# A freed PSUM bank for the variance, and the product with V ahead of the scores, in the transformer layers of a fused four-block kernel

## The chip, the cores and the metric

The kernel runs on one core of a Trainium2 chip, as one launch. The metric is the device time of that launch in microseconds (us). Five engines take part: TensorE (PE; its weight loads are listed apart as PEld), VectorE (DVE), ScalarE (ACT), GpSimd (POOL) and SyncE (SP), which issues the transfers. Each engine runs its own instructions in program order, and they meet only through semaphores.

## The reference

The input is 16 sequences of 512 tokens with 256 channels. Four blocks follow each other: an RWKV layer, a gated MLP, a state-space scan, and two transformer layers (l = 0 and 1). The change touches only the transformer layers:

```python
def _layer(x, ...):
    h = shift_token(x)                       # half of the channels come from the token before
    q, k, v = split(h @ wqkv, 3)             # 8 heads of 64
    q, k = rotary_xpos(l2norm(q) * qs, l2norm(k) * ksc)
    o = local_attention(q, k, v)             # windows of 128 tokens, each sees itself and the one before
    x = x + o @ wo
    h = shift_token(x)
    h = (h - mean(h)) / sqrt(var(h) + 1e-05) * lg + lb
    a, g = split(h @ w1 + b1, 2)
    return x + (a * gelu(g)) @ w2 + b2
```

## The kernel before

A layer works through 16 batches (sequences). A batch is cut into 8 **ticks**, two for each window of 128 tokens (half of the heads in each). All engines run the same list of ticks, written out by hand in `tick` once for each engine; the order in which an engine's instructions stand in `tick` is the order in which it runs them. Work of three batches overlaps: in one tick the projections of a new batch run, the attention of that batch some ticks later, and the output product, normalisation and MLP of the batch before it. The number `d` (0 to 7) of the tick is counted from the start of the MLP part (`MLP_AT = 11` ticks behind the projections); the text speaks of "tick d0" to "tick d7". In time they follow as d0, d1, ..., d7, d0 of the next batch. `rel` is the batch whose MLP runs, `old` the one before it, whose last MLP product (w2) still runs in d1 to d3.

The attention of a tick is a ring over three engines. TensorE computes the **scores** (L1337) into the two S banks; VectorE takes the masked maximum (L1675); ScalarE the exponentials (L1542); VectorE divides (L1760); TensorE transposes the probabilities (`turn_probs`, L1348) into the same S banks; VectorE copies them out (`tprob`, L1785). The **product with V** (`attend`, L1363) reads that copy one tick later. Both the scores of tick n and the product with V of tick n - 1's probabilities wait for the same `tprob`. In the first two ticks of a batch (d0 and d1) the scores have half the columns, since the first window has none before it; the product with V that goes with them, one tick later, is half as long in d1 and d2.

Ticks are of two kinds. In d0, d2, d4 and d6 VectorE also does the sums of squares of q and k, the low part of the attention output (`ol`, L1751) and the two rotary products (`sin`, `cos`, L1704), all of it between the maximum and `tprob`; TensorE closes the tick with one projection (V; in d0 it stands near the start). In d1, d3, d5 and d7 VectorE scales q and k (`rot`, L1737), TensorE transposes them (`turn_qk`, L1325) and closes the tick with two projections (q and k, L1303).

Banks 6 and 7 of PSUM are shared by all products outside the attention (L1400 and the channel sums, L1425). `bank` says which product has which bank, `order` in which order they come, and `bank_free` derives from the two whom each one waits for: the reader of the product that had the bank before. `mean` and `var` are channel sums by a product with ones. `residual2` (VectorE, L1690) reads `w20` and `w21`, the two halves of the w2 product; for `w20` it stands in tick d2 behind the rotary products and ahead of `tprob`, and signals `z2`. The variance's Ln and Exp (ACT, L1609, L1611), the normalisation (POOL, L1830) and the rotary sum (POOL, L1864) follow `var` in that tick.

Of the kernel before, what the change touches and what calls it, by code (L numbers as in the profile page):

```python
# [18 lines left out]
CH = C // P  # L19
# [53 lines left out]
def build(nc, ins, out):  # L73
    with ExitStack() as ctx:
# [27 lines left out]
        transformer_layer(nc, sem, ins, 0, z_mid, x_mid, z_next)  # L102
        next_stage()
        transformer_layer(nc, sem, ins, 1, z_next, x_mid, out)


# [1041 lines left out]
def transformer_layer(nc, sem, ins, l, z_dram, x_dram, out):  # L1148

    last_layer = l == DEPTH - 1  # L1150
    with ExitStack() as ctx:
# [21 lines left out]
        for name, n in sizes.items():  # L1173
# [29 lines left out]
        TURN_QK, SCORES, ATTEND, MLP_AT = 2, 3, 4, 11  # L1203
        PASSES = ((0, 0), (0, 1), (1, 0))

        bank = dict(wo0=6, wo1=7, mean=6, w20=7, w21=6, var=7, g0=6, g1=7, g2=6, mean2=7, a0=7, a1=6, var2=7, a2=7,
                    g3=6, g4=7, x5=6, a3=7, a4=6)
        order = ["wo0", "wo1", "mean", "w20", "var", "w21", "g0", "g1", "g2"] + ["mean2"] * last_layer + \
            ["a0", "a1"] + ["var2"] * last_layer + ["a2", "g3", "g4", "x5", "a3", "a4"]
# [8 lines left out]
        G = {k: sem(f"tr{l}_" + k) for k in names}  # L1218
# [12 lines left out]
        def wait(eng, s, value):  # L1231

            if not (isinstance(value, int) and value <= 0):
                eng.wait_ge(s, value)

        def nth(i, per_phase, rel, j):

            return i * (2 * per_phase) + (per_phase * rel + j + 1)
# [15 lines left out]
        def behind(a, t, lag):  # L1254

            return a + (t - lag) // TICKS, (t - lag) % TICKS
# [41 lines left out]
        def _(pe):  # L1298
# [18 lines left out]
            def project_v(i, rel, w):  # L1317
                wait(pe, G["vcopy"], nth(i, NWIN, rel, w - 1))
                project(rel, w, V_BANK).then_inc(G["v"], 1)
# [32 lines left out]
            def attend(i, rel, g):  # L1352
                w, half = g // 2, g % 2
                first = 0 if w else 1
                pe.wait_ge(G["tprob"], nth(i, TICKS, rel, g))
                if half == 0:
                    wait(pe, G["ol"], nth(i, NWIN, rel, w - 1))
                for k in range(2):
                    b = 2 * half + k
                    for blk in range(first, 2):  # L1360
                        for e in range(2):
                            head = 2 * b + e
                            last = nc.tensor.matmul(ps[e * DH:(e + 1) * DH, O_BANK, b * WIN:(b + 1) * WIN],  # L1363
                                                    V[:, w - 1 + blk, head * DH:(head + 1) * DH],
                                                    tprob[:, 2 * e + k, blk * WIN:(blk + 1) * WIN],
                                                    start=blk == first, stop=blk == 1, skip_group_check=True)
                if half == 1:
                    last.then_inc(G["o"], 1)
# [35 lines left out]
            def out_product(i, rel, h):  # L1404
                if h == 0:
                    pe.wait_ge(G["ol"], nth(i, NWIN, rel, NWIN - 1))
                split_product(bank[f"wo{h}"], P, Wo, h * P, ohl, OB).then_inc(G["wo"], 1)
# [16 lines left out]
            def channel_sum(name, rows):  # L1424
                nc.tensor.matmul(ps[:, bank[name]], ones[:], rows, start=True, stop=True).then_inc(G[name], 1)  # L1425

            def tick(i, a, t, live):
                w = t // 2
                rel, d = behind(a, t, MLP_AT)
                old = rel - 1  # L1430
                rq, gq = behind(a, t, TURN_QK)
                rs, gs = behind(a, t, SCORES)
                ra, ga = behind(a, t, ATTEND)

                def free(name):
                    if live(rel):
                        bank_free(i, rel, name)
                    elif name in ("w20", "w21", "mean2", "var2"):
                        bank_free_alone(i, old, name)

                def bank_free_alone(i, old, name):
                    if name in ("w20", "w21"):
                        wait(pe, G["hidf"], nth(i, HID_B, old, HID_B - 1))
                    elif name == "mean2":
                        wait(pe, G["z2"], nth(i, CH, old, 1))
                    else:
                        wait(pe, G["cen2"], nth(i, 1, old, 0))

                if live(rs):
                    scores(i, rs, gs)  # L1450
                if live(ra):
                    attend(i, ra, ga)

                if d == 0 and live(a):
                    project_v(i, a, w)
                if d == 0 and live(rel):
                    free("wo0")
                    out_product(i, rel, 0)
                if d == 1 and live(old):
                    free("w20")  # L1460
                    back(i, old, 0, (0,))
                if d == 1 and live(rel):
                    pe.wait_ge(G["zsum"], nth(i, 1, rel, 0))
                    free("mean")
                    channel_sum("mean", zsum)
                if d == 2 and live(old):
                    back(i, old, 0, (1, 2))
                if d == 2 and live(rel):
                    pe.wait_ge(G["csum"], nth(i, 1, rel, 0))
                    if live(old):  # L1470
                        pe.wait_ge(G["z2"], nth(i, CH, old, 0))
                    channel_sum("var", csq[:, 0])
                if d == 3 and live(old):
                    free("w21")
                    back(i, old, 1, (0, 1))
                if d in (4, 5, 6, 7) and live(rel):
                    for name in {4: ("g0", "g1", "g2"), 5: ("a0", "a1"), 6: ("a2", "g3", "g4", "x5"), 7: ("a3",)}[d]:
                        free(name)
                        hidden(i, rel, name)
                if t % 2 == 0 and live(rq):  # L1480
                    turn_qk(i, rq, gq // 2)

                if live(rs):
                    turn_probs(i, rs, gs)

                if d == 0 and live(rel):
                    free("wo1")
                    out_product(i, rel, 1)
                if d == 3 and live(old):
                    back(i, old, 1, (2,))  # L1490
                if last_layer and d == 4 and live(old):
                    pe.wait_ge(G["zsum2"], nth(i, 1, old, 0))
                    free("mean2")
                    channel_sum("mean2", xo[:, 0])
                if last_layer and d == 5 and live(old):
                    pe.wait_ge(G["csum2"], nth(i, 1, old, 0))
                    free("var2")
                    channel_sum("var2", xo[:, 0])
                if d == 7 and live(rel):
                    free("a4")  # L1500
                    hidden(i, rel, "a4")
                if t % 2 == 0 and live(a):
                    project_qk(i, a, w)
                if t % 2 == 1 and d != 0 and live(a):
                    project_v(i, a, w)
# [453 lines left out]
```

## Time and profile before

| | us |
|---|---|
| median of 3 runs | 6282.54 (6279.98 to 6282.55) |
| profiled execution, its own time | 6276.34 |
| its span, first to last instruction | 6274.6 |
| where the two transformer layers' scores start and end in it | 3238.1 to 6168.4 |

The profiled execution is 6.2 us under the median; its time lies 1.7 us over its span. The transformer layers are thus the second half of the time. A "wait" row names the waiting engine and line, the one waited for, the total, how often and the longest. In a timeline row stand start, duration, engine, line and operation; in brackets how long the engine was idle before it, and who ended that. A matmul in 32-bit float is two rows' worth of instructions, so the 4 score matmuls of a tick appear as x8 and the 8 products with V as x16.

### The profile page before, as it was taken

The page shows a single profiled execution, that of the slowest core. Times are in us where ns is not written, and L with a number is a line of the kernel's source. Part 1 is how long each engine was busy: PE and PEld are TensorE (multiplying, and loading weights), DVE is VectorE, ACT ScalarE, POOL GpSimd, SP SyncE. Part 2 cuts the span into 40 slices and gives each one's busy share as a digit, 9 for nine tenths or more (in the row PEclk, how much of TensorE's full clock was granted, in tenths as well). Part 3 has the DMA queues.
Part 4 walks back from the last instruction along what each step waited for, and adds up shares of the span by engine and source line. Part 5 has one row for each costly group of instructions (what it writes and reads, how often), then busy time and mean ns, then how long its engine had stood idle before and what let it go on. Part 6 is the DMA issues. An engine that isn't in the chain of part 4 may idle for free. (4 is left out here: it accounts for less than half of the span.)

```text
span 6274.6 us, 65600 instructions
## 1 busy us (share of the span) xinstructions
PE 4980.8 (79%) x21952; PEld 3267.5 (52%) x21952; DVE 4299.4 (69%) x6544; ACT 3098.8 (49%) x5738; POOL 2053.0 (33%) x1092
## 2 busy tenths in 40 slices
PE   6899887888666666766648898888875988888886
PEld 4666664666322222222226666666654666666664
DVE  6888862222599999999946676667645766666673
ACT  4555543333344444444425566556643665565554
POOL 0222221222244544544512332323321333333333
PEclk8999998999878888888869999999987999999998
DMA  1000002000000000000010000000000000000000
GB/s 46 31 30 24 27 21 76 0 0 0 2 7 13 10 10 13 10 10 13 10 50 11 11 13 13 15 11 15 11 33 21 14 14 18 21 18 18 18 18 21
DMA packets 31734, 112.38 MB, mean 18 GB/s; under 512 B 4752, under 2 KB 5712, under 8 KB 30544
## 3 DMA queue, kind: packets, MB, share of 16 engines
q1 hardware_dynamic: 31440, 108.71, 4.8%
q8 instruction: 154, 2.52, 0.2%
q14 instruction: 140, 1.15, 0.1%
HBM read 66.75 MB, written 41.94 MB: 17 GB/s over the span
## 5 line engine op out<-in xcount | busy, mean ns | idle before, releaser
L1137 POOL TENSOR_TENSOR mb_hc<-mb_h,mb_crow 128x1024 f32<-128x1024 f32 x256 | 646.5, 2528 | 813.3 <-DVE mb_h L1104 733.3
L1675 DVE CUSTOM_DVE_ANT_0 tr_work<-tr_ps,tr_mask 128x256 f32<-128x256 f32 (+1 forms) x1024 | 337.8, 386 | 537.8 <-issue 537.0
L865 PE MATMUL mb_ps<-mb_hc,mb_ident 128*128 128x512 f32 x1024 | 570.9, 688 | 153.0 <-POOL mb_hc L1137 153.0
L1104 DVE TENSOR_TENSOR_SCAN mb_h<-mb_abar,mb_bel 128x1024 f32<-128x1024 f32 x256 | 678.2, 2649 | 4.7
L1542 ACT ACTIVATE tr_work<-tr_work,tr_nmax 128x256 f32<-128x256 f32 (+1 forms) x1024 | 480.8, 471 | 303.0 <-DVE tr_nmax L1675 301.5
L1864 POOL TENSOR_TENSOR tr_work<-tr_work 128x512 f32<-128x512 f32 x256 | 321.6, 1279 | 724.5 <-DVE tr_work L1704 724.5
L943 ACT ACTIVATE mb_abar<-mb_delta,mb_a 128x512 f32<-128x512 f32 x256 | 184.8, 722 | 566.3 <-DVE mb_h L1104 340.5
L865 PEld LDWEIGHTS mb_ps<-mb_hc,mb_ident 128*128 128x128 f32 x1024 | 216.1, 216 | 388.0 <-POOL mb_hc L1137 203.7
L563 POOL TENSOR_TENSOR rw_k2l<-rw_k2f,rw_k2h 128x1024 fp32r<-128x1024 f32 x64 | 168.2, 2630 | 737.6 <-ACT rw_k2h L352 737.6
L1785 DVE COPY tr_work<-tr_ps 128x1024 f32<-128x1024 f32 (+1 forms) x256 | 277.4, 1084 | 171.3 <-PE tr_ps L1348 171.1
L1807 POOL TENSOR_TENSOR tr_hidl<-tr_work,tr_hidh 128x512 fp32r<-128x512 f32 x192 | 246.2, 1296 | 442.4 <-ACT tr_hidh L1571 437.7
L1097 DVE TENSOR_TENSOR mb_bel<-mb_du,mb_ps 128x1024 f32<-128x1024 f32 x256 | 306.2, 1196 | 100.5 <-PE mb_ps L853 99.8
L1348 PE MATMUL tr_ps<-tr_ident,tr_work 128*128 128x128 f32 x1792 | 278.2, 302 | 95.4 <-DVE tr_work L1760 94.7
L1303 PE MATMUL tr_ps<-tr_wh,tr_zh 128*128 128x512 f32 x768 | 283.9, 452 | 84.1 <-POOL tr_zl L1799 84.1
L1760 DVE TENSOR_SCALAR tr_work<-tr_work,tr_rinv 128x256 f32<-128x256 f32 (+1 forms) x1024 | 337.3, 392 | 9.0
L1348 PEld LDWEIGHTS tr_ps<-tr_ident,tr_work 128*128 128x128 f32 x1792 | 230.1, 156 | 172.5 <-DVE tr_work L1760 128.4
L1704 DVE TENSOR_TENSOR tr_work<-tr_ps,tr_rope 128x1024 f32<-128x1024 f32 x256 | 300.4, 1214 | 0.0
L1534 ACT ACTIVATE tr_work<-tr_ps 128x1024 f32<-128x1024 f32 x128 | 131.3, 1026 | 337.9 <-PE tr_ps L1303 337.9
L1337 PE MATMUL tr_ps<-tr_kT,tr_qT 64*128 64x256 f32 (+1 forms) x2048 | 269.4, 381 | 34.6 <-DVE tr_work L1785 19.1
L853 PE MATMUL mb_ps<-mb_rows,mb_pick 96*128 96x512 bf16 x512 | 183.8, 424 | 134.0 <-ACT mb_crow L998 86.4
L1400 PE MATMUL tr_ps<-tr_h2h,tr_wh 128*128 128x512 f32 (+1 forms) x704 | 247.3, 433 | 22.2 <-POOL tr_h2l L1834 9.9
L1363 PE MATMUL tr_ps<-tr_work 128*64 128x128 f32 x3584 | 254.3, 281 | 0.0
(270 smaller groups left out, 12255.2 us busy)
## 6 DMA issues: line engine op xcount, KB each, us to landing
rw_xin<-x_dram SPq DMA_DIRECT2D x16, 512.0 KB, 3.5
rw_xo<-x_dram SPq DMA_DIRECT2D x16, 512.0 KB, 3.5
x_rw<-rw_xo SPq DMA_DIRECT2D x16, 512.0 KB, 2.6
X<-x_rw SPq DMA_DIRECT2D x16, 512.0 KB, 3.2
x_mid<-X SPq DMA_DIRECT2D x16, 512.0 KB, 2.6
z_mid<-mb_z SPq DMA_DIRECT2D x16, 512.0 KB, 2.6
tr_zin<-z_mid SPq DMA_DIRECT2D x16, 512.0 KB, 3.3
z_next<-tr_zf SPq DMA_DIRECT2D x16, 512.0 KB, 3.1
```

The lines of the kernel that those rows point to most:

```text
L865: last = nc.tensor.matmul(ps[:, ACC_BANK + h], ident[:], hc[st % DEEP][:, h], start=st == 0, stop=st == N - 1)
L1097: nc.vector.tensor_tensor(bel[st % 2][:], du[:], ps[:, B_BANK + st % 2:B_BANK + st % 2 + 1] .broadcast_to([P, CH, T]), ALU.mult).then_inc( ...
L1104: nc.vector.tensor_tensor_scan(hst[st % DEEP][:].rearrange("p h t -> p (h t)"), abar[st % 2][:].rearrange("p h t -> p (h t)"), bel[st % 2] ...
L1137: nc.gpsimd.tensor_tensor(hc[st % DEEP][:], hst[st % DEEP][:], crow[st % DEEP][:].unsqueeze(1).broadcast_to([P, CH, T]), ALU.mult).then_in ...
L1303: last = nc.tensor.matmul(ps[:, b], zhl[zp][:, h, tok:tok + WIN], Wqkv[wp][:, h, b * INNER:(b + 1) * INNER], start=n == 0 and h == 0, stop ...
L1348: last = nc.tensor.transpose(ps[:, S_BANK + e, at:at + WIN], prob[:, 2 * e + k, blk * WIN:(blk + 1) * WIN], ident[:])
L1542: last = nc.scalar.activation(prob[:, n, first:], prob[:, n, first:], ACT.Exp, scale=-1.0, bias=nmax[:, n:n + 1], accum_out=rsum[:, n:n + 1])
L1675: nc.vector.tensor_tensor_reduce(prob[:, n, first:], both_banks[:, n, first:], mask[:, first:], -1.0, 3.0e38, ALU.add, ALU.min, nmax[:, n: ...
L1704: return nc.vector.tensor_tensor(to.rearrange("p a (h d) -> p a h d", d=DH), ps[:, Q_BANK:Q_BANK + 2].rearrange("p a (h d) -> p a h d", d=DH),
L1760: last = nc.vector.tensor_scalar(prob[:, n, first:], prob[:, n, first:], rinv[:, n:n + 1], None, ALU.mult)
L1785: nc.vector.tensor_copy(tprob[:, :, first:], both_banks[:, :, first:]).then_inc(G["tprob"], 1)
L1864: last = nc.gpsimd.tensor_tensor(dst[:, :, e], dst[:, :, e], src[:, :, 1 - e], ALU.add)
```

## The change

Two things. First, `var` gets bank 6 and `w21` bank 7 (they had 7 and 6). The variance then follows `mean` in bank 6 and no longer `w20` in bank 7; the explicit wait for `z2` ahead of it goes, and its general rule (`mean` must have been read) takes its place. `w21` follows `w20` in bank 7 and waits for the `z2` of `w20`. Second, in every tick `attend` is issued ahead of `scores`.

```diff
-        bank = dict(wo0=6, wo1=7, mean=6, w20=7, w21=6, var=7, g0=6, g1=7, g2=6, mean2=7, a0=7, a1=6, var2=7, a2=7,
+        bank = dict(wo0=6, wo1=7, mean=6, w20=7, w21=7, var=6, g0=6, g1=7, g2=6, mean2=7, a0=7, a1=6, var2=7, a2=7,
...
                 def bank_free_alone(i, old, name):
-                    if name in ("w20", "w21"):
+                    if name == "w20":
                         wait(pe, G["hidf"], nth(i, HID_B, old, HID_B - 1))
+                    elif name == "w21":
+                        wait(pe, G["z2"], nth(i, CH, old, 0))
...
+                if live(ra):
+                    attend(i, ra, ga)
                 if live(rs):
                     scores(i, rs, gs)
-                if live(ra):
-                    attend(i, ra, ga)
...
                 if d == 2 and live(rel):
                     pe.wait_ge(G["csum"], nth(i, 1, rel, 0))
-                    if live(old):
-                        pe.wait_ge(G["z2"], nth(i, CH, old, 0))
+                    free("var")
                     channel_sum("var", csq[:, 0])
```

TensorE's order in tick d2 shows both parts. The names in brackets are semaphores under the first name that their number had in the program: rw_o is `tprob`, rw_dn is the copy of k, rw_sqr is `csum`, rw_mean_b is `z2`, rw_hid is `cen` (the reading of `mean`), rw_rwh is `pn`, the divided probabilities. Before:

```order
L1337 MATMUL tr_ps<-tr_kT,tr_qT 128x256 [waits rw_o,rw_dn]
L1337 MATMUL tr_ps<-tr_kT,tr_qT 128x256 x3
L1363 MATMUL tr_ps<-tr_work 64x128 [waits rw_o]
L1363 MATMUL tr_ps<-tr_work 64x128 x3
L1400 MATMUL tr_ps<-tr_hidl,tr_wh 128x512 x6
L1400 MATMUL tr_ps<-tr_hidh,tr_wl 128x512 x6
L1425 MATMUL tr_ps<-tr_work,tr_ones 128x512 [waits rw_mean_b,rw_sqr]
L1348 MATMUL tr_ps<-tr_ident,tr_work 128x128 [waits rw_rwh]
```

Of the change:

```order
L1363 MATMUL tr_ps<-tr_work 64x128 [waits rw_o]
L1363 MATMUL tr_ps<-tr_work 64x128 x3
L1337 MATMUL tr_ps<-tr_kT,tr_qT 128x256 [waits rw_o,rw_dn]
L1337 MATMUL tr_ps<-tr_kT,tr_qT 128x256 x3
L1400 MATMUL tr_ps<-tr_hidl,tr_wh 128x512 x6
L1400 MATMUL tr_ps<-tr_hidh,tr_wl 128x512 x6
L1425 MATMUL tr_ps<-tr_work,tr_ones 128x512 [waits rw_hid,rw_sqr]
L1348 MATMUL tr_ps<-tr_ident,tr_work 128x128 [waits rw_rwh]
```

The four half-size products with V moved ahead of the scores, and the variance's product (L1425) waits for `cen` where it waited for `z2`. The same piece in tick d6, where TensorE goes on to the MLP's input products (rw_var_n says that the bank's reader is done). Before:

```order
L1337 MATMUL tr_ps<-tr_kT,tr_qT 128x256 [waits rw_o,rw_dn]
L1337 MATMUL tr_ps<-tr_kT,tr_qT 128x256 x3
L1363 MATMUL tr_ps<-tr_work 64x128 [waits rw_o]
L1363 MATMUL tr_ps<-tr_work 64x128 x7
L1400 MATMUL tr_ps<-tr_h2h,tr_wh 128x512 [waits rw_var_n]
```

Of the change:

```order
L1363 MATMUL tr_ps<-tr_work 64x128 [waits rw_o]
L1363 MATMUL tr_ps<-tr_work 64x128 x7
L1337 MATMUL tr_ps<-tr_kT,tr_qT 128x256 [waits rw_o,rw_dn]
L1337 MATMUL tr_ps<-tr_kT,tr_qT 128x256 x3
L1400 MATMUL tr_ps<-tr_h2h,tr_wh 128x512 [waits rw_var_n]
```

All eight products with V stand ahead of the four score matmuls, and what follows them is as it was. The other engines keep their order in every tick, and SP's list is the same.

## Rows read from the trace of the kernel before

**Rows 1.** Busy time of each engine in two steady stretches, one for each layer.

```profile
3300.00:4640.00 1340.00, 1184.15 (x7039) 889.93 (x7040) 922.09 (x2353) 771.10 (x1800) 405.62 (x285) 0.97 0.04 12
4830.00:6130.00 1300.00, 1150.55 (x6722) 851.26 (x6721) 895.07 (x2256) 758.25 (x1752) 476.30 (x325) 0.97 0.05 17
```

The columns are length, busy us of PE, PEld, DVE, ACT and POOL, granted clock of TensorE, DMA share, GB/s.

**Rows 2.** Waits of TensorE, 3280 to 6130: total us, times, longest.

```profile
PE tr_ps L1425 <- DVE tr_zf L1690: 127.4, 28, 4.6
PE tr_ps L1348 <- DVE tr_work L1760: 84.7, 68, 4.5
PE tr_ps L1325 <- DVE tr_work L1737: 50.6, 39, 7.4
```

**Rows 3.** Timeline of TensorE over one batch of layer 1, ticks d7 to d6.

```profile
5074.65 1.13 PE L1337 MATMUL tr_ps<-tr_kT,tr_qT 64*128 64x256 f32 x8
5075.71 1.09 PE L1363 MATMUL tr_ps<-tr_work 128*64 128x128 f32 x16
...
5079.39 1.09 PE L1325 MATMUL tr_ps<-tr_ident,tr_work 128*128 128x128 f32 x8 [0.96 <-DVE tr_work L1737]
5081.62 1.09 PE L1348 MATMUL tr_ps<-tr_ident,tr_work 128*128 128x128 f32 x8 [1.13 <-DVE tr_work L1760]
...
5086.86 0.71 PE L1337 MATMUL tr_ps<-tr_kT,tr_qT 64*128 64x128 f32 x8
...
5091.02 1.17 PE L1400 MATMUL tr_ps<-tr_oh,tr_wh 128*128 128x512 f32 x4 [0.83 <-DVE tr_ol L1751]
...
5097.58 0.71 PE L1337 MATMUL tr_ps<-tr_kT,tr_qT 64*128 64x128 f32 x8
...
5105.43 1.13 PE L1337 MATMUL tr_ps<-tr_kT,tr_qT 64*128 64x256 f32 x8
5106.49 0.66 PE L1363 MATMUL tr_ps<-tr_work 128*64 128x128 f32 x8
...
5114.61 2.07 PE L1425 MATMUL tr_ps<-tr_work,tr_ones 128*128 128x512 f32 x2 [4.50 <-DVE tr_zf L1690]
...
5119.44 1.14 PE L1337 MATMUL tr_ps<-tr_kT,tr_qT 64*128 64x256 f32 x8
...
5130.80 1.13 PE L1337 MATMUL tr_ps<-tr_kT,tr_qT 64*128 64x256 f32 x8
...
5140.77 1.13 PE L1337 MATMUL tr_ps<-tr_kT,tr_qT 64*128 64x256 f32 x8
...
5149.89 1.13 PE L1425 MATMUL tr_ps<-tr_xo,tr_ones 128*128 128x512 f32 x2 [1.20 <-POOL tr_xo L1842]
...
5153.75 1.13 PE L1337 MATMUL tr_ps<-tr_kT,tr_qT 64*128 64x256 f32 x8
```

**Rows 4.** Timeline of VectorE in ticks d6 and d2 of the same stretch.

```profile
5065.61 0.42 DVE L1675 CUSTOM_DVE_ANT_0 tr_work<-tr_ps,tr_mask 128x256 f32<-128x256 f32 x1 [5.02 <-issue]
...
5073.29 1.21 DVE L1785 COPY tr_work<-tr_ps 128x1024 f32<-128x1024 f32 x1
...
5111.54 2.35 DVE L1704 TENSOR_TENSOR tr_work<-tr_ps,tr_rope 128x1024 f32<-128x1024 f32 x2
5113.81 0.74 DVE L1690 SCALAR_TENSOR_TENSOR tr_zf<-tr_ps,tr_par,tr_zf 128x512 f32<-128x512 f32 x1
```

**Rows 5.** Tick d2 of layer 1's first MLP batch (no `old`): two successive scores on TensorE.

```profile
4846.80 1.14 PE L1337 MATMUL tr_ps<-tr_kT,tr_qT 64*128 64x256 f32 x8
...
4856.53 1.14 PE L1337 MATMUL tr_ps<-tr_kT,tr_qT 64*128 64x256 f32 x8 [0.98 <-DVE tr_work L1785]
```

**Rows 6.** Tick d2 of another batch of layer 1: two successive scores.

```profile
5286.84 1.13 PE L1337 MATMUL tr_ps<-tr_kT,tr_qT 64*128 64x256 f32 x8
...
5302.11 1.13 PE L1337 MATMUL tr_ps<-tr_kT,tr_qT 64*128 64x256 f32 x8
```

**Rows 7.** ScalarE in tick d7: the first exponential (its engine busy up to it).

```profile
5078.10 0.51 ACT L1542 ACTIVATE tr_work<-tr_work,tr_nmax 128x256 f32<-128x256 f32 x1
```

**Rows 8.** GpSimd and VectorE side by side in tick d1.

```profile
5098.86 1.08 POOL L1824 TENSOR_TENSOR tr_work<-tr_zf 128x512 f32<-128x512 f32 x1
...
5099.19 1.84 DVE L1737 TENSOR_TENSOR tr_work<-tr_work,tr_ss 128x1024 f32<-128x1024 f32 x1
```

## The prediction

> **What bounds the kernel now.** I read the busy time first, then TensorE's waits, then one batch instruction by instruction on TensorE, VectorE, ScalarE and GpSimd. In the steady part of both transformer layers TensorE is busy 88% (1184.15 of 1340, 1150.55 of 1300) and VectorE 69%, at a granted clock of 0.97 [rows 1]. So TensorE is nearly the bound, and what can be won there is its waits. The list of those waits has one at the top: the variance's product waits for `residual2` of `w20`, 28 times and 127.4 us, 4.55 us each [rows 2]. After it come the transposes of the probabilities, which wait for the division (84.7 us), and those of q and k, which wait for `rot` (50.6 us) [rows 2]: two waits on work that follows from the scores of the same tick.
>
> The batch shows where a tick begins. From scores to scores it takes 12.21 (d7), 10.72 (d0), 7.85 (d1), 14.01 (d2), 11.36 (d3), 9.97 (d4) and 12.98 us (d5) [rows 3]. The product with V runs 1.09 us, half of it 0.66; from its first row to the next product it is some 1.05 and 0.6 (an estimate: in d7 1.09 of busy time less an overlap as between 5074.65 + 1.13 and 5075.71). Before, it lies in the time in which VectorE takes the maximum, where TensorE would otherwise run on with the MLP products or wait.
>
> **What the freed bank gives (tick d2).** In d2 TensorE waits 4.50 us for `residual2`, which VectorE does only after both rotary products (5111.54 + 2.35, then 0.74 up to 5114.55) [rows 3, 4]. Nothing of the attention needs that: the divided probabilities are there when the rotary products begin, at 5111.5. With the wait gone TensorE does the variance in the gap, transposes the probabilities at about 5111.6, and VectorE can copy them out right behind `residual2`. What is late next is VectorE's own chain: maximum, sums, division, rotary products, `residual2`, `tprob`. The trace has this tick without the wait. In the first MLP batch of layer 1 there is no `old`, so no `z2` to wait for and no `residual2`; from scores to scores it takes 9.73 us, and the next scores wait 0.98 us for `tprob`: VectorE ends it [rows 5]. To that come `residual2`, 0.74, and the half product with V which now stands ahead of the scores, 0.6: 11.07 us.
>
> Before, this tick takes 14.01 in one batch and 15.27 in another [rows 3, 6]. The two do the same work; they differ in how long TensorE runs at the lower of its two clock levels (1.2 instead of 2.4 GHz) after the wait: the pair of rows of the variance takes 2.07 us right behind the 4.50 us of idling [rows 3]. So the gain is 2.9 to 4.2 us a batch; I take the middle, **3.6**. `w21` takes over the wait for `z2`, but it is issued in d3, behind scores that wait for a `tprob` that VectorE makes after `residual2`: it costs nothing. If that cover failed it would cost TensorE the 0.74 of `residual2`. The variance's Ln and Exp and the normalisation start some 3 us earlier and free nothing that was waited for elsewhere.
>
> **What the moved product costs.** Both products wait for the same `tprob`, so the product with V begins no earlier than the scores did, and the scores begin 1.05 us later (0.6 in d1 and d2, the latter counted above). TensorE's own work in a tick is unchanged. So the cost is nothing where TensorE reaches the transposes after their input is there, and the whole 1.05 where VectorE's or ScalarE's chain from the scores ends the tick.
>
> - d6 and d7: in d6 VectorE works without a gap from the maximum at 5065.61 to the end of `tprob` at 5074.50, and the scores follow 0.15 us later [rows 3, 4]: no slack, +1.0. In d7 TensorE waits 0.96 for `rot` and 1.13 for the division [rows 3]; `rot` comes 2 us later, so its wait grows by 1.0. But the division waited for exponentials that ScalarE began only at 5078.10, 3.45 us after the scores, since it was busy until then [rows 7]; that gives back the 1.0 that came from d6. Together +1.05 (between 0 and 2.1).
> - d0: TensorE waits 0.83 for `ol` [rows 3], which follows ScalarE's copy, which stands behind the exponentials. +1.0 (0 to 1.05).
> - d1: `rot` takes 1.84 us where it meets a GpSimd operation that ends at 5099.94 [rows 8]; begun 0.6 later it meets 0.15 us of it instead of 0.75. So its end hardly moves: +0.1 (0 to 0.6). The Trainium skill ("SBUF — State Buffer", "SBUF: two separate sides") says that a VectorE operation with two SBUF inputs and a GpSimd one lock each other out for a whole instruction; the 1.84 us agree, and by the rule alone `rot` would end where it ends now and d1 cost nothing.
> - d3: 4 products of w21 still lie ahead of the transposes, and the tick is TensorE's own work with little to spare: +0.4 (0 to 1.05).
> - d4 and d5: d4 is VectorE's chain again, but d5 is then held by ScalarE's gelu of d4 and, in layer 1, by the second variance, for which TensorE waits 1.20 us for GpSimd [rows 3]; both hang on the MLP products, which are not moved. What d4 loses, d5 mostly has to spare: +0.2 (0 to 2.1).
>
> Sum of a full batch: 1.05 + 1.0 + 0.1 + 0.4 + 0.2 - 3.6 = -0.85 us. There are 14 such batches in a layer, 28 in all: -24. The first two batches of a layer have no wait for `z2` but pay for the moved product; with no or half an MLP to hide it I take 9 us a layer (6 to 12: eight ticks at 0.5 to 1, seven at 0.3 to 0.6): +18. And TensorE's clock: the one long wait goes, but the waits in d7 (0.96 and 1.13, then about 2.0 and 0.35) and d0 (0.83, then 1.85) grow. A further spell at the lower level costs 1.26 us (15.27 - 14.01); I take one in every second batch, +18 (0 to 70). Total: -24 + 18 + 18 = **+12 us** on 6276.3, and with the 6.2 us by which the median of the runs lies above the profiled execution, **6295 us**.
>
> On idling the Trainium skill ("TensorE: Matmul & The Clock Gate", "Part 1: The HAM clock gate") says that "the default state is throttled, and activity releases the throttle". Here the 2.07 us behind 4.50 us of idling agree. By the rule each longer wait of the changed kernel is a place where the clock may fall, which is the third rival's mechanism.
>
> **The rivals.** A difference of 0.2%, some 12.5 us, is about what a measurement of this kernel can tell from no change.
>
> 1. *The moved product is mostly hidden.* For it: TensorE's busy 88%, and waits on the scores' chain in all of 135 us over 28 to 30 batches [rows 2], 4.7 us a batch, which shows slack in the other ticks. Against it: d6 shows none. If only d0 and half of the rest cost anything, a batch gains 3.6 - 1.6 = 2.0: -56, and +9 at the start: 6235. If nothing costs, the gain of d2 is 3.6 + 0.6 and 28 batches give -118: 6165.
> 2. *No tick hides it.* Six ticks at 1.05 and one at 0.6 cost 6.9, a batch loses 3.3: +92, +18 at the start, 6393. For it: each tick is a ring in which the scores lie. It decides as soon as the seven ticks together cost more than 3.6 a batch.
> 3. *The clock.* The sum is as forecast, but the longer waits of d7 and d0 each bring a spell at the lower level in every batch: 2 x 1.26 x 28 = 70 in place of 18: 6347. Against it: the transposes behind the 0.96 and the 1.13 us take 1.09 us both, so neither of these waits has brought the clock down in this batch [rows 3].
> 4. *The bank does nothing*, because something else of d2 ends as late: then only the costs stay, 2.75 + 0.6 a batch, +94 + 18 + 18: 6413. The 9.73 us [rows 5] speak against it.
>
> **How the numbers follow.** The forecast, the two parts nearly cancelling, has 0.47 (own range 6265 to 6330); rival 1 0.26, rival 2 0.12, rival 3 0.12, rival 4 0.03. Rivals 1 and 2 to 4 reach from 6165 to 6413; leaving out a tenth at each end gives 6215 to 6370. Faster by over 0.2%: rival 1 and 0.03 of the forecast, 0.29. Within: 0.25, all from the forecast, which lies on its edge. Slower: 0.19 of it and rivals 2 to 4, 0.46.
>
> **What would show it.** Tick d2 from scores to scores at about 11.1, ended by `tprob`; no row of the variance that waits for `residual2`; no 2.07 us behind it. d6 some 0.9 us longer than now, d0 at 11.7, d1 near 7.9, d7 near 12.3, with TensorE's wait for `rot` in d7 near 2 us and for `ol` in d0 near 1.85. VectorE's wait ahead of the maximum longer by about 1 us a tick where TensorE begins it. I am wrong if d6 or d0 stay at their lengths (rival 1), if d3, d4 and d5 each grow by 1 us (rival 2), or if the granted clock falls below 0.97 (rival 3).

## The result, and the profile after

The changed kernel takes 6341.0 us, the median of 4 runs (6333.56 to 6342.73), against 6281.26 us for the kernel before on the same chip (4 runs). The ratio is 1.0093 with an interval of 1.0076 to 1.0111: slower by 60 us, where the forecast was 12 us slower than the median that it started from. The profiled execution took 6342.73 us with a span of 6340.9 us, 66.3 us more than the 6274.6 us of before.

The two steady stretches first, one for each layer (columns as in [rows 1]).

```profile
3300.00:4680.00 1380.00, 1190.35 (x7108) 889.44 (x7108) 921.79 (x2361) 775.60 (x1809) 419.33 (x288) 0.97 0.04 12
4880.00:6190.00 1310.00, 1134.72 (x6600) 834.22 (x6599) 885.85 (x2202) 747.40 (x1721) 469.63 (x321) 0.97 0.05 17
```

TensorE is busy 86% and 87% in place of 88% [rows 1], at the same mean granted clock of 0.97. So the 60 us are neither more work nor, on balance, a lower clock: they are waits. TensorE's waits between 3280 and 6190 (total us, times, longest):

```profile
PE tr_ps L1348 <- DVE tr_work L1761: 107.9, 122, 5.1
PE tr_ps L1325 <- DVE tr_work L1738: 107.7, 54, 7.4
PE tr_ps L1363 <- DVE tr_work L1786: 56.1, 44, 2.2
PE tr_ps L1400 <- ACT tr_work L1560: 31.3, 29, 1.1
```

The row that stood at the top before, the variance behind `residual2` with 127.4 us [rows 2], is gone. In its place the wait for `rot` has doubled (50.6 to 107.7), the one for the division has grown (84.7 to 107.9), and there is a row that had no counterpart: an MLP product (L1400) waits 29 times, 31.3 us in all, for a copy on ScalarE (L1560, the **gate copy**, which takes a gate product out of PSUM for the gelu).

One batch of layer 1 on TensorE, from d7 to the start of d6. A tick now begins with its product with V (L1363).

```profile
5501.56 1.09 PE L1325 MATMUL tr_ps<-tr_ident,tr_work 128*128 128x128 f32 x8 [2.00 <-DVE tr_work L1738]
...
5513.19 1.67 PE L1400 MATMUL tr_ps<-tr_oh,tr_wh 128*128 128x512 f32 x4 [1.79 <-DVE tr_ol L1752]
...
5528.80 0.66 PE L1363 MATMUL tr_ps<-tr_work 128*64 128x128 f32 x8
...
5533.33 1.02 PE L1425 MATMUL tr_ps<-tr_work,tr_ones 128*128 128x512 f32 x2
...
5539.70 1.09 PE L1363 MATMUL tr_ps<-tr_work 128*64 128x128 f32 x16 [1.57 <-DVE tr_work L1786]
...
5551.10 1.09 PE L1363 MATMUL tr_ps<-tr_work 128*64 128x128 f32 x16
...
5557.31 0.73 PE L1400 MATMUL tr_ps<-tr_h2h,tr_wh 128*128 128x512 f32 x2 [1.08 <-ACT tr_work L1560]
...
5562.08 1.09 PE L1363 MATMUL tr_ps<-tr_work 128*64 128x128 f32 x16
...
5568.88 1.09 PE L1325 MATMUL tr_ps<-tr_ident,tr_work 128*128 128x128 f32 x8 [1.58 <-DVE tr_work L1738]
...
5573.00 1.12 PE L1425 MATMUL tr_ps<-tr_xo,tr_ones 128*128 128x512 f32 x2 [1.76 <-POOL tr_xo L1843]
...
5576.84 1.09 PE L1363 MATMUL tr_ps<-tr_work 128*64 128x128 f32 x16
```

In d2 (5528.80 to 5539.70) the variance follows the products ahead of it without a wait and takes 1.02 us in place of 2.07 [rows 3]; `tprob` ends the tick. In d7 and d0 the waits for `rot` and for `ol` are 2.00 and 1.79 us, where they were 0.96 and 0.83 [rows 3]. The two places that the forecast had not seen are in d4, at 5557.31, and in d5, at 5568.88 and 5573.00.

To read the trace by ticks I took, for each, the time from its first product of the attention (scores before, product with V after) to that of the next, as a mean over the third to the fifteenth batch of a layer:

| tick | layer 0 before | after | layer 1 before | after | change | forecast |
|---|---|---|---|---|---|---|
| d0 | 10.72 | 12.18 | 10.72 | 11.98 | +1.46, +1.26 | +1.0 |
| d1 | 7.88 | 7.94 | 7.88 | 7.94 | +0.06, +0.06 | +0.1 |
| d2 | 14.52 | 10.89 | 14.72 | 10.89 | -3.63, -3.83 | -3.6 |
| d3 | 11.10 | 11.39 | 11.10 | 11.40 | +0.29, +0.30 | +0.4 |
| d4 and d5 | 20.93 | 22.58 | 24.01 | 26.55 | +1.65, +2.54 | +0.2 |
| d6 and d7 | 22.85 | 23.99 | 22.50 | 24.26 | +1.14, +1.76 | +1.05 |
| first two batches | 159.7 | 170.3 | 157.4 | 172.5 | +10.6, +15.1 | +9, +9 |

The rows of ticks add up to +0.97 us a batch in layer 0 and +2.09 in layer 1; 13 batches of each and the first two make 12.6 + 27.2 + 10.6 + 15.1 = 65.5 of the 66.3 us. The forecast had -0.85 a batch, and a term of its own for the clock.

### The profile page after: what moved, and what is told of

Same layout as the page of the kernel before. It is cut to its first block and busy times, and to the rows that moved or that the text cites. A ratio compares the mean times of both kernels' runs of the same rounds, so it can differ in the third digit from the quotient of the medians.

```text
span 6340.9 us, 65622 instructions
## 1 busy us (share of the span) xinstructions
PE 4980.3 (79%) x21952; PEld 3252.4 (51%) x21952; DVE 4303.3 (68%) x6544; ACT 3093.9 (49%) x5738; POOL 2059.7 (32%) x1092
## 5 line engine op out<-in xcount | busy, mean ns | idle before, releaser
L1400 PE MATMUL tr_ps<-tr_h2h,tr_wh 128*128 128x512 f32 (+1 forms) x704 | 253.2, 442 | 73.2 <-ACT tr_work L1560 32.4
L1363 PE MATMUL tr_ps<-tr_work 128*64 128x128 f32 x3584 | 254.3, 281 | 65.9 <-DVE tr_work L1786 61.2
L1363 PEld LDWEIGHTS tr_ps<-tr_work 128*64 128x64 f32 x3584 | 191.9, 137 | 165.5 <-DVE tr_work L1786 93.4
```

The lines of the kernel that those rows point to most:

```text
L1400: last = nc.tensor.matmul(ps[0:m, to], w[wp][:, b, cols:cols + m], rows[rp][:, b], start=n == 0 and b == 0, stop=n == 2 and b == blocks - 1)
```

## The experiments

**One half at a time: the bank alone.** The scores stand ahead of the product with V again, and bank 6 stays. This tells whether the bank's gain is what d2 was said to give, apart from the order.

```diff
+                if live(rs):
+                    scores(i, rs, gs)
                 if live(ra):
                     attend(i, ra, ga)
-                if live(rs):
-                    scores(i, rs, gs)
```

> Only the banks of the change; the scores stay ahead of the product with V. Theory (the bank pays, the order costs): tick d2 falls to 9.73 + 0.74 = 10.5 us from scores to scores, a gain of 3.5 to 4.8 us a batch over 28 batches, no other tick changes: 6165 us (6145 to 6185). Rival (the bank does nothing, something else of d2 ends as late): 6281 us and d2 still above 13.5 us.

Measured: 6153.57 us (6150.31 to 6159.0), ratio 0.9794 (0.9778 to 0.9811). That is 127 us faster than before. The tick d2 is 10.41 us in both layers, and all other ticks are as before to 0.3 us. TensorE in one such d2:

```profile
5392.78 1.13 PE L1337 MATMUL tr_ps<-tr_kT,tr_qT 64*128 64x256 f32 x8
...
5397.31 1.02 PE L1425 MATMUL tr_ps<-tr_work,tr_ones 128*128 128x512 f32 x2
...
5403.19 1.14 PE L1337 MATMUL tr_ps<-tr_kT,tr_qT 64*128 64x256 f32 x8 [1.64 <-DVE tr_work L1786]
```

and VectorE in the same tick:

```profile
5398.90 2.35 DVE L1705 TENSOR_TENSOR tr_work<-tr_ps,tr_rope 128x1024 f32<-128x1024 f32 x2
5401.16 0.75 DVE L1691 SCALAR_TENSOR_TENSOR tr_zf<-tr_ps,tr_par,tr_zf 128x512 f32<-128x512 f32 x1
5401.82 1.22 DVE L1786 COPY tr_work<-tr_ps 128x1024 f32<-128x1024 f32 x1
```

The variance has no wait, and VectorE runs without a gap from the rotary products over `residual2` to `tprob`, for which the scores then wait 1.64 us. The bank is worth what the forecast said, and the whole loss comes from the order.

**The order alone.** The kernel before, with the product with V ahead of the scores.

```diff
-                if live(rs):
-                    scores(i, rs, gs)
                 if live(ra):
                     attend(i, ra, ga)
+                if live(rs):
+                    scores(i, rs, gs)
```

> Only the order of the change; the banks stay, so the variance still waits for residual2. Theory (the two parts add up): the whole change costs 60 us; without the bank's 117 us it costs about 177, 6458 us (6430 to 6480), with d2 at about 15 us and the other ticks as in the whole change. Rival (the order costs little and the bank's gain is what was lost): 6300 us or less.

Measured: 6482.22 us (6475.27 to 6487.01), ratio 1.0317 (1.0298 to 1.0335): 202 us slower, 2 us above the upper end of what was expected. The halves add up to -127 + 202 = +75 where both together give +60. Of the 15 us between, some 10 are in d2: the order lengthens it by 0.8 us here (15.37 and 15.53 in place of 14.52 and 14.72) and by 0.48 beside the freed bank (10.89 in place of 10.41). The rest was not traced to one place. TensorE in d2 of this run:

```profile
5635.29 2.07 PE L1425 MATMUL tr_ps<-tr_work,tr_ones 128*128 128x512 f32 x2 [5.09 <-DVE tr_zf L1690]
5637.16 1.91 PE L1348 MATMUL tr_ps<-tr_ident,tr_work 128*128 128x128 f32 x8
```

With the variance still behind `residual2`, the later scores lengthen the wait from 4.50 to 5.09 us, and the transposes behind it run at the lower clock for longer (1.91 us, granted clock 0.50 from 5635.3 to 5639; 1.56 us at 5116.47 in the kernel before, and 1.09 where the clock is up). That cost falls away with the bank.

**Which ticks: d4 and d5 with the scores first.** The changed kernel, but in the two ticks that the forecast had as nearly free the old order stands.

```diff
+                if live(rs) and d in (4, 5):
+                    scores(i, rs, gs)
                 if live(ra):
                     attend(i, ra, ga)
-                if live(rs):
+                if live(rs) and d not in (4, 5):
                     scores(i, rs, gs)
```

> The whole change, but in ticks d4 and d5 the scores stand ahead of the product with V again. Theory (d4 and d5 are the mis-sized term: they grew by 1.65 us a batch in layer 0 and 2.5 in layer 1): they fall back to about 20.6 and 23 us in sum, 28 batches give -58: 6283 us (6265 to 6300). Rival (the excess comes from the clock and from all ticks): these ticks fall by no more than 1.05 us each where VectorE ends them, 6310 us or more.

Measured: 6290.68 us (6283.5 to 6300.32, 10 runs), ratio 1.0021 (1.0011 to 1.003). d4 is 10.09 and 10.17 us, d5 10.89 and 13.40, all within 0.3 of before, and 50 us of the 60 are back. The order in these two ticks is where the kernel lost most of what the forecast missed.

**One of the two each time.** The same edit with `d == 4` alone, then with `d == 5` alone, to tell whether the two ticks pay for one reason or for two.

```diff
+                if live(rs) and d == 4:
+                    scores(i, rs, gs)
                 if live(ra):
                     attend(i, ra, ga)
-                if live(rs):
+                if live(rs) and d != 4:
                     scores(i, rs, gs)
```

> The whole change, but in tick d4 the scores stand ahead of the product with V. Theory (d4 loses its 1 us, and d5 its own share because rot begins behind GpSimd's subtraction for z): d4 falls to 9.75 and 9.97 us, the rows of rot in d5 stay at 3 us, TensorE still waits over 1 us for it; 28 batches at 1.0: 6313 us (6303 to 6323). Rival (d5's share hangs on the gate copies of d4 alone): d4 and d5 both fall back, 6290 us or less, with rot at 1.22 us.

> The whole change, but in tick d5 the scores stand ahead of the product with V. Theory (rot and the subtraction meet only when the scores of d5 are late): rot takes 1.22 us in every d5, TensorE no longer waits for it there, d4 stays at 10.7 and 11.0 us; 28 batches gain 0.7 (layer 0) and 1.5 (layer 1): 6310 us (6298 to 6322). Rival (the meeting comes from the gate chain, which d4 moves): rot stays at 3 us and the time within 10 us of 6341.

Measured with d4 restored: 6310.37 us (6307.44 to 6326.37), ratio 1.0054 (1.0034 to 1.0073); with d5 restored: 6310.61 us (6305.25 to 6312.06), ratio 1.0049 (1.0034 to 1.0065). Each gives back 31 or 30 us of 6341, together 61, where both at once gave 50: two costs that overlap little.

The first is in d4. Of TensorE's waits over the whole run the row for the gate copy is there with d5 restored, and there is none like it where d4 is restored:

```profile
PE tr_ps L1400 <- ACT tr_work L1562: 32.6, 30, 1.1
```

Where it comes from is seen on ScalarE in d4 of the changed kernel, in the batch shown above,

```profile
5553.77 0.51 ACT L1543 ACTIVATE tr_work<-tr_work,tr_nmax 128x256 f32<-128x256 f32 x1 [1.54 <-DVE tr_nmax L1676]
...
5556.59 1.25 ACT L1560 ACTIVATE tr_work<-tr_ps,tr_par 128x512 f32<-128x512 f32 x2
...
5561.05 1.06 ACT L1565 ACTIVATE tr_work<-tr_work 128x1024 f32<-128x1024 f32 x1
```

and in d4 of the kernel before:

```profile
5132.45 0.51 ACT L1542 ACTIVATE tr_work<-tr_work,tr_nmax 128x256 f32<-128x256 f32 x1 [0.52 <-DVE tr_nmax L1675]
...
5139.73 1.06 ACT L1564 ACTIVATE tr_work<-tr_work 128x1024 f32<-128x1024 f32 x1
```

ScalarE's list has the exponentials ahead of the gate copies, and the exponentials wait for the maximum of the scores: 1.54 us in place of 0.52. The third MLP product of the tick, `g2`, has bank 6 after `g0`, so it can't begin until the gate copy of `g0` has emptied it. On TensorE of the kernel before it began without a wait:

```profile
5136.00 0.73 PE L1400 MATMUL tr_ps<-tr_h2h,tr_wh 128*128 128x512 f32 x2
```

So the scores' delay reaches the MLP products through ScalarE's order and a shared bank, and with them the gelu (L1565, before L1564): it starts 9.95 us into d4 (5561.05 - 5551.10) where it started 8.93 us into it (5139.73 - 5130.80 [rows 3]).

But this wait isn't what makes d4 itself longer. In layer 0 TensorE still reaches the end of d4 too early and waits there for `tprob`. VectorE and TensorE in one d4 of the changed kernel:

```profile
3457.04 0.42 DVE L1676 CUSTOM_DVE_ANT_0 tr_work<-tr_ps,tr_mask 128x256 f32<-128x256 f32 x1 [4.14 <-issue]
...
3464.22 1.22 DVE L1786 COPY tr_work<-tr_ps 128x1024 f32<-128x1024 f32 x1
...
3465.50 1.09 PE L1363 MATMUL tr_ps<-tr_work 128*64 128x128 f32 x16 [0.50 <-DVE tr_work L1786]
```

VectorE's chain from the maximum to the end of `tprob` takes 8.40 us (3457.04 to 3465.44), as in every d4 of both kernels. It begins later because the scores do, and the next product follows its end by 0.05 to 0.13 us in 9 of layer 0's 13 batches: it ends the tick. With `g2` on time TensorE would only wait longer for `tprob` there. In layer 1, where TensorE has the second mean to do as well, `tprob` ends 0.36 us ahead of the next tick (5560.50 + 1.22, 5562.08), so at most some 0.3 us a batch of d4 can be the bank's there.

The second is in d5, and plainest in layer 1. A layer's input z is held as a rounded high part, which ScalarE makes, and a low part, the rest, which GpSimd makes by a subtraction once for each batch, in d5. This subtraction and VectorE's `rot`, with d4 restored:

```profile
5546.09 3.16 DVE L1740 TENSOR_TENSOR tr_work<-tr_work,tr_ss 128x1024 f32<-128x1024 f32 x1
...
5545.99 2.18 POOL L1802 TENSOR_TENSOR tr_zl<-tr_zin,tr_zh 128x1024 fp32r<-128x1024 f32 x1 [2.30 <-ACT tr_zh L1526]
```

and with d5 restored:

```profile
5539.96 1.22 DVE L1740 TENSOR_TENSOR tr_work<-tr_work,tr_ss 128x1024 f32<-128x1024 f32 x1
...
5540.87 2.35 POOL L1802 TENSOR_TENSOR tr_zl<-tr_zin,tr_zh 128x1024 fp32r<-128x1024 f32 x1 [2.31 <-ACT tr_zh L1526]
```

With the scores first, `rot` begins 0.91 us ahead of the subtraction and takes 1.22 us; otherwise it begins 0.10 us behind it and takes 3.16. The mean of `rot` in d5 is 1.37 us in layer 0 and 1.68 in layer 1 before, 1.43 and 3.11 in the changed kernel; in layer 1 it is 2.98 with d4 restored and 1.61 with d5 restored.

**The meeting with `rot` put off.** The order of the change, but GpSimd waits for `rot` before its subtraction.

```diff
+                rq, gq = behind(a, t, TURN_QK)
                 if t == 0 and live(a):
+                    if live(rq):
+                        pool.wait_ge(G["rot"], nth(i, NWIN, rq, gq // 2))
                     split_z(i, a)
```

> The whole change, but in tick d5 GpSimd's subtraction for the low part of z waits until VectorE has done rot. Theory (in d5 rot meets this subtraction, which now begins 0.1 us ahead of it, and takes 3.15 us in place of 1.22): rot takes 1.22 us again, TensorE's wait for it in d5 falls from 1.58 us to below 0.3, and 28 batches gain 1.0 to 1.6 us each, -28 to -45: 6305 us (6290 to 6320). Rival (d5 is late because of the exponentials, which hang on the gate copies of d4): rot is short again but the division is not earlier, under 0.3 us a batch, 6335 us.

Measured: 6351.89 us (6347.01 to 6354.81), ratio 1.0113 (1.0096 to 1.013). This missed: it was to be faster than the changed kernel, by the theory, and is 11 us slower. The meeting with `rot` is gone, as meant (1.22 us in both layers' d5), but not the price. VectorE, GpSimd and TensorE in one d5 of layer 1:

```profile
5576.57 1.22 DVE L1738 TENSOR_TENSOR tr_work<-tr_work,tr_ss 128x1024 f32<-128x1024 f32 x1
...
5578.60 2.46 DVE L1761 TENSOR_SCALAR tr_work<-tr_work,tr_rinv 128x256 f32<-128x256 f32 x4
...
5577.96 2.17 POOL L1800 TENSOR_TENSOR tr_zl<-tr_zin,tr_zh 128x1024 fp32r<-128x1024 f32 x1 [3.80 <-DVE tr_work L1738]
...
5581.12 1.70 PE L1348 MATMUL tr_ps<-tr_ident,tr_work 128*128 128x128 f32 x8 [2.04 <-DVE tr_work L1761]
```

The subtraction now lies on the division, whose 4 operations take 2.46 us in place of 1.14; the transposes wait 2.04 us for them and then take 1.70 us, in part at the lower clock (granted 0.59 from 5581.1 to 5583). Layer 1's d5 does get shorter, 14.02 against 15.52, but layer 0's gets longer, 12.78 against 11.54: there the 4 divisions take 2.45 us in the mean, against 1.65 in the changed kernel and 1.22 before. So the theory had one half of the meeting only. In layer 0 the changed kernel meets too, with the division in place of `rot`, as VectorE and GpSimd show in one d5:

```profile
3469.09 1.22 DVE L1738 TENSOR_TENSOR tr_work<-tr_work,tr_ss 128x1024 f32<-128x1024 f32 x1
...
3471.42 1.87 DVE L1761 TENSOR_SCALAR tr_work<-tr_work,tr_rinv 128x256 f32<-128x256 f32 x4
...
3469.29 3.07 POOL L1800 TENSOR_TENSOR tr_zl<-tr_zin,tr_zh 128x1024 fp32r<-128x1024 f32 x1 [2.33 <-ACT tr_zh L1524]
```

`rot` is there 0.20 us ahead of the subtraction, which therefore ends only at 3472.36, in the middle of the divisions; in 9 of 13 batches they take 1.86 us or more.

**The subtraction made short, after and before.** To take the meeting away without moving anything, GpSimd's subtraction covers 32 of 512 columns once the first batches of a layer are through; the low part of z is left out in the others. The same edit in the kernel before is the control.

```diff
-                nc.gpsimd.tensor_tensor(zhl[1][:, :, 1:T + 1], zin[rel % 2][:], zhl[0][:, :, 1:T + 1].bitcast(F32),
+                n = T if isinstance(i, int) and i < 2 else 32
+                nc.gpsimd.tensor_tensor(zhl[1][:, :, 1:n + 1], zin[rel % 2][:, :, 0:n],
+                                        zhl[0][:, :, 1:n + 1].bitcast(F32),
                                         ALU.subtract).then_inc(G["zl"], 1)
```

> The changed kernel with its full order, but GpSimd's subtraction for z covers 32 of the 512 columns in all batches after the first four; it leaves out the low part of z in the other columns, so that the operation is short and can hardly meet VectorE. Theory (in d5 the later rot and division run into this subtraction: rot takes 3.11 us in layer 1, the division 1.65 us in place of 1.22 in layer 0): rot and the division go back to 1.22 and 1.14 us in both layers' d5, layer 0's d5 falls from 11.54 to about 11.0, layer 1's from 15.52 to 13.5 to 14.2, and the kernel takes about 6311 us (6295 to 6325). The waits of d4 (the gate copy) stay, d4 near 11.0. Rival (the meeting is only a symptom, d5 is longer because the exponentials are later): d5 stays within 0.3 us and the time at 6330 to 6345.

> The kernel before with the same short subtraction (32 of 512 columns, the low part of z left out in the others), as a control for the run with the full order. Theory: before, the subtraction hardly meets rot (1.37 and 1.68 us) and the division (1.22 and 1.15), so little is to be won: 6275 us (6262 to 6283), d5 10.6 and 13.2 to 13.7. The difference between the two kernels with the short subtraction is then 36 us (25 to 45) in place of 60. Rival: the subtraction costs as much here, both fall alike, and the difference stays at 55 to 65.

Measured: 6313.92 us (6312.08 to 6317.63), ratio 1.006 (1.0042 to 1.0078), with the order of the change, and 6271.94 us (6264.9 to 6283.14), ratio 0.9994 (0.9984 to 1.0004), with that of before. The first stands 38 us over the kernel before in the same set of runs (6276.34 us), where the change stood 60 over it: it wins some 22 us from the short subtraction. The second wins nothing that can be told. The distance between the two falls from 60 to 42 us, inside what the theory had. The short operation beside VectorE in one d5 of layer 1 with the changed order:

```profile
5551.10 0.31 POOL L1801 TENSOR_TENSOR tr_zl<-tr_zin,tr_zh 128x64 fp32r<-128x64 f32 x1 [2.27 <-ACT tr_zh L1524]
...
5553.23 1.14 DVE L1761 TENSOR_SCALAR tr_work<-tr_work,tr_rinv 128x256 f32<-128x256 f32 x4
```

`rot` falls to 1.22 and 1.41 us in the mean and the divisions to 1.20 and 1.14. d5 takes 10.80 us in layer 0 and 13.26 in layer 1, where the control has 10.68 and 13.99: without the meeting the order costs d5 nearly nothing. d4 stays at 11.05 and 11.22 us, where the control has 9.97 and 10.16, and the wait for the gate copy with it (32.6 us), so d4's cost doesn't hang on the subtraction.

**A better version.** With the bank alone, `residual2` of `w20` still stands ahead of `tprob` on VectorE, for which TensorE waits. Since the variance no longer needs it there, it can go behind.

```diff
-                if d == 2 and live(old):
-                    residual2(i, old, 0)
...
-                if d == 3 and live(old):
-                    residual2(i, old, 1)
+                if d in (2, 3) and live(old):
+                    residual2(i, old, d - 2)
```

> The banks of the change with the scores ahead, and VectorE does the residual of w20 behind the copy of the turned probabilities, no longer ahead of it. Theory (once the variance no longer waits, VectorE's chain ends d2, and the residual's 0.74 us is part of it): d2 falls from 10.41 to about 9.7 us and, with 28 batches at 0.7, the time is 20 us under that of the banks alone: 6134 us (6128 to 6145). Rival (TensorE ends d2, or the product of w21 in d3 now waits for this residual): 6150 us or more.

Measured: 6136.49 us (6125.27 to 6146.35), ratio 0.9767 (0.9753 to 0.9781), the fastest of all: 17 us under the bank alone, with d2 at 9.74 us. VectorE and TensorE at the end of one d2:

```profile
5391.16 1.22 DVE L1784 COPY tr_work<-tr_ps 128x1024 f32<-128x1024 f32 x1
5392.29 0.75 DVE L1691 SCALAR_TENSOR_TENSOR tr_zf<-tr_ps,tr_par,tr_zf 128x512 f32<-128x512 f32 x1
...
5392.52 1.13 PE L1337 MATMUL tr_ps<-tr_kT,tr_qT 64*128 64x256 f32 x8 [1.00 <-DVE tr_work L1784]
```

`residual2` now runs beside the scores, and the wait for `tprob` is 1.00 us in place of 1.64.

## Why the prediction had the sign and missed the size

6341 us lies inside the whole range (6215 to 6370), but outside that of the likeliest case (6265 to 6330): the profiled execution was to be 12 us longer and is 66. That the sign came out is partly luck. A full batch was to gain 0.85 us and loses 0.97 and 2.09; the forecast was a loss only by the two terms of +18, and the one for the clock was a guess of one spell in every second batch.

- **d2 (-3.6): right.** It measured -3.63 and -3.83, the tick is 10.89 us where 11.07 was worked out, and `tprob` ends it. The bank alone gave 127 us, where the forecast's gain without the product's cost, 28 times 4.2 us, is 118. The reading from layer 1's first MLP batch, a batch in which the wait was missing, held.
- **`w21`'s new wait at nothing: right.** The waits of the changed kernel have no row for it.
- **d1 (+0.1), d3 (+0.4): right.** +0.06 and +0.3. In d1 `rot` takes 1.28 to 1.30 us in the mean where it took 1.84, since begun later it meets less of the GpSimd operation.
- **d6 and d7 (+1.05): right in layer 0** with +1.14, of which d6 has 0.95 and d7 0.19. In layer 1 it is +1.76, and the rest is the clock, below.
- **d0 (+1.0): right as a wait, short as a time.** Where the clock stays up d0 takes 11.60 us in place of 10.72, +0.88. In 10 of 26 batches there is now a spell at the lower level, which there was in none before, and d0 takes 12.86.
- **d4 and d5 (+0.2): the step that failed.** The forecast had d4 lose its time on VectorE's chain and d5 mostly spare it, since the gelu and the second variance "hang on the MLP products, which are not moved". d4 did lose it, by that chain (+0.89 and +0.71). But d5 gave nothing back: the two together measured +1.65 and +2.54, 2.1 in the mean, the upper end of the term's own range. The 1.9 us too little are 53 us over 28 batches, about all of the 54 us that the forecast was short by; what else it had too low and too high nearly cancels. The three runs with restored ticks show that it is here (31 us back with d4 restored, 30 with d5, 50 with both). Two parts of the step were wrong. The products are moved: `g2` waits for its bank behind ScalarE's later exponentials, so the gelu starts 1.02 us later in d4, along with the tick's end. And in d5 `rot` in layer 1 and the division in layer 0 are pushed into GpSimd's subtraction (with the subtraction short, the distance to the control is 18 us less). With that meeting gone, d4 and d5 together cost 0.33 us more than in the control in layer 1, near the forecast, but 1.19 in layer 0.
- **First two batches (+9 a layer): too low** at +10.6 and +15.1. In the first batch's d6, the second batch's d2 and, in layer 1, its d3 there is more time at the lower clock than before; most other ticks of the second batch grow by 0.2 to 1.0 us each, as those of full batches do. No run took these two batches apart.
- **The clock (+18): the right size in the sum of what it added, but not as it was told.** A spell costs 1.26 us in d0 (12.86 - 11.60), as taken. New ones stand in d0 (10 of 26 batches), d7 (12 in place of 5) and layer 1's d5. But the time at the lower level between the layers' first and last scores fell from 304 to 263 us, since d2 of a full batch no longer has any, where it had 4.5 to 5.0 us in the mean. That gain is inside d2's -3.6.

Of the rivals, the first (mostly hidden) and the fourth (the bank does nothing) are excluded by the two halves. The fourth's sum is what the order costs by itself, and with 202 us measured against some 130 worked out (94 + 18 + 18) it shows the same term too small. The second (no tick hides it) is right for d4, d5, d6 and d0, wrong for d1, d3 and d7. The third (a spell in d7 and d0 in every batch) came true in 10 of 26 batches in d0 and 12 in d7.

How the delay reaches d5 of layer 1 can be followed in the batch above. VectorE and GpSimd of the changed kernel,

```profile
5565.67 3.15 DVE L1738 TENSOR_TENSOR tr_work<-tr_work,tr_ss 128x1024 f32<-128x1024 f32 x1
...
5565.56 2.18 POOL L1800 TENSOR_TENSOR tr_zl<-tr_zin,tr_zh 128x1024 fp32r<-128x1024 f32 x1 [2.30 <-ACT tr_zh L1524]
```

and of the kernel before:

```profile
5143.33 1.22 DVE L1737 TENSOR_TENSOR tr_work<-tr_work,tr_ss 128x1024 f32<-128x1024 f32 x1
...
5144.25 2.35 POOL L1799 TENSOR_TENSOR tr_zl<-tr_zin,tr_zh 128x1024 fp32r<-128x1024 f32 x1 [2.31 <-ACT tr_zh L1523]
```

The subtraction begins 3.48 us after the first product of the tick in both (5565.56 - 5562.08, 5144.25 - 5140.77 with the scores there): it doesn't hang on the scores. `rot` does, some 2.57 us behind them in both, and the scores stand 1.02 us later in the tick (5563.10 in place of 5562.08). That is enough to turn the order of the two around: `rot` ends 1.08 us after the subtraction's end at 5567.74, as if it had only then begun. The Trainium skill ("SBUF — State Buffer", "SBUF: two separate sides") says that of a VectorE operation with two SBUF inputs and a GpSimd operation whichever starts first holds the shared port pair for the whole instruction; the 3.15 against 1.22 us agree, with GpSimd first by 0.11 us. The forecast had weighed this rule in d1, where the delay moved `rot` out of the meeting, and not in d5, where it moved it in.

From `rot` the delay goes on to the end of the tick by way of ScalarE, where the squares for the second variance (L1628) stand behind the copies of q and k (L1529), which wait for TensorE's transposes behind `rot`. ScalarE and GpSimd in this d5:

```profile
5569.57 0.60 ACT L1529 ACTIVATE tr_qT<-tr_ps 128x512 f32<-128x512 f32 x1 [2.13 <-PE tr_ps L1325]
...
5570.54 1.06 ACT L1628 ACTIVATE tr_xo<-tr_zf 128x1024 f32<-128x1024 f32 x1
...
5571.68 1.27 POOL L1843 TENSOR_TENSOR tr_xo<-tr_xo 128x512 f32<-128x512 f32 x1 [3.93 <-ACT tr_xo L1628]
```

TensorE's variance at 5573.00 waits for the last of these. So in this batch the second variance hangs on `rot`, and not only on the MLP products as the forecast had it.

What stays open: no run gave `g2` a bank of its own. The 31 us of d4 are shown to hang on d4's order. The rows put most of d4's own length on VectorE's chain; how much of it d5 would give back if the gelu came on time, nobody measured.

## What to carry to other kernels

When an instruction is put ahead of another on a nearly full engine, go round the ring of every stage and ask which engine's list the later result stands in: work that "isn't moved" is moved if its bank is emptied by an engine that has the delayed work ahead of that copy. A row in the list of waits isn't yet a price: the 31 us for the gate copy cover a time in which, in layer 0, TensorE would have waited for `tprob` anyway. Look for operations on other engines that keep their time while the delayed ones shift, since a shift of one microsecond can turn a harmless neighbour into a meeting on a port or take one away. And when a change has two halves, price and time each alone: here one was worth -127 us and the other cost 202.

## What the runs showed of the hardware that was not expected

The meeting of a VectorE and a GpSimd operation is not tied to operations with two SBUF inputs: the division, with one tensor in SBUF and a scalar for each partition, took 1.87 us beside the subtraction in the changed kernel's layer 0 and 2.46 in the run in which GpSimd waited for `rot`, in place of 1.14.

How long TensorE idles doesn't by itself tell what its clock does next. In layer 1's first MLP batch of the kernel before a wait of 3.47 us was followed by transposes at their usual 1.09 us, and the granted clock was 1.00 from 4849.6 to 4856.5:

```profile
4853.05 1.09 PE L1348 MATMUL tr_ps<-tr_ident,tr_work 128*128 128x128 f32 x8 [3.47 <-DVE tr_work L1760]
```

But behind 1.79 us in d0 of the changed kernel the output products took 1.67 us (at 5513.19, granted clock 0.57 from there to 5516.3), where they took 1.17 behind 0.83 us [rows 3], and the same tick has the same work without a spell in 16 of 26 batches. The Trainium skill ("TensorE: Matmul & The Clock Gate", "Part 1: The HAM clock gate") says that the window over which the clock gate judges activity runs free; a spell in 10 of 26 like batches agrees.
